# Ten places where the order of instructions is changed in a transformer layer on eight cores

**Trace summary.** How to read it: one execution, slowest core, us unless ns; L and a number is a source line. 1 busy time by engine, 2 the same in 40 slices (tenths; PEclk the granted TensorE clock), 3 DMA queues, 4 the chain that set the end, 5 groups by cost and what they waited for, 6 DMA issues and landing times.

```text
span 251.5 us, 5347 instructions; the slowest of 8 cores (249.8 to 251.5 us)
## 1 busy us (share of the span) xinstructions
PE 241.7 (96%) x1934; PEld 234.1 (93%) x1934; DVE 176.2 (70%) x393; ACT 149.0 (59%) x395; POOL 139.7 (56%) x150
## 2 busy tenths in 40 slices
PE   7799999999999999999999999998999999999995
PEld 7699979999999999999999989898999899999984
DVE  1667697778778688888977795799656775333374
ACT  2276898888887668668585593745455323333331
POOL 2345589888894626435344329786857834333320
PEclk9999999999999999999999999999999999999999
DMA  5999234255360000220200000231200001000001
GB/s 119 311 300 343 100 121 131 89 167 167 93 218 30 0 1 3 83 86 1 83 3 0 4 0 3 85 104 66 83 3 0 0 3 43 3 0 4 1 0 42
DMA packets 5786, 18.17 MB, mean 72 GB/s; under 512 B 896, under 2 KB 1408, under 8 KB 5632
## 3 DMA queue, kind: packets, MB, share of 16 engines
q1 hardware_dynamic: 5616, 17.84, 22.1%
q10 hardware_dynamic: 144, 0.00, 0.0%
HBM read 17.31 MB, written 0.52 MB: 71 GB/s over the span
## 4 chain that ended last, share of the span: by engine, by line
PE 64%; DVE 12%; POOL 11%; issue 8%; DMA 2%; ACT 2%; SPq 0%; POOLq 0%; DVEq 0%; ACTq 0%
PE ps_o L138 4%; PE ps_s L138 4%; PE ps_s L140 4%; PE ps_o L140 4%; PE ps_q L138 4%; PE ps_s L139 4%; PE ps_o L139 4%; PE ps_v L138 4%; POOL late_lo L1427 4%; PE ps_q L140 4%; PE ps_q L139 4%; PE ps_v L139 3%; PE ps_v L140 3%; PE ps_k L138 3%; PE ps_k L140 3%
## 5 line engine op out<-in xcount | busy, mean ns | idle before, releaser
L1436 POOL TENSOR_TENSOR wsum_lo<-wsum,wsum_hi 128x256 fp32r<-128x256 f32 (+1 forms) x24 | 22.3, 930 | 38.2 <-ACT wsum_hi L897 38.2
L1114 DVE TENSOR_REDUCE negmax<-ps_s 128x2 f32<-128x512 f32 x32 | 21.9, 688 | 15.6 <-PE ps_s L140 15.4
L1427 POOL TENSOR_TENSOR qk_lo<-raw_chunk,qk_hi 128x512 fp32r<-128x512 f32 x16 | 20.8, 1300 | 10.5 <-ACT qk_hi L857 10.5
L897 ACT CAST wsum_hi<-wsum 128x256 fp32r<-128x256 f32 (+1 forms) x24 | 11.5, 480 | 23.6 <-DVE wsum L1129 23.5
L1459 POOL TENSOR_TENSOR first_weighted<-glu,weightT 128x256 f32<-128x256 f32 x14 | 10.7, 768 | 25.9 <-DVE glu L1242 25.9
L880 ACT ACTIVATE probs<-ps_s,negmax 128x256 f32<-128x256 f32 x48 | 22.6, 476 | 3.3 <-DVE negmax L1114 3.3
L1427 POOL TENSOR_TENSOR vo_lo<-raw_chunk,vo_hi 128x512 fp32r<-128x512 f32 x16 | 20.8, 1301 | 4.4 <-ACT vo_hi L857 4.4
L1427 POOL TENSOR_TENSOR late_lo<-raw_chunk,late_hi 128x512 fp32r<-128x512 f32 x14 | 19.7, 1419 | 2.2 <-DVE chosen_by_rank L1207 2.2
L946 ACT CAST v_hi<-second_weighted 128x256 fp32r<-128x256 f32 x14 | 5.7, 409 | 23.7 <-POOL second_weighted L1459 22.7
L138 PE MATMUL ps_o<-values_hi,vo_hi 128*128 128x256 f32 x64 | 18.4, 288 | 0.3 <-POOL values_lo L1440 0.3
L138 PE MATMUL ps_s<-pair_hi 128*128 128x256 f32 x64 | 18.5, 288 | 0.0
(11 more groups left out here) (304 smaller groups left out, 1012.3 us busy)
## 6 DMA issues: line engine op xcount, KB each, us to landing
raw_chunk<-heads SPq DMA_DIRECT2D x15, 512.0 KB, 6.0
raw_chunk<-ffn SPq DMA_DIRECT2D x12, 512.0 KB, 3.9
mod_rest_sb<-mod_rest SPq DMA_DIRECT2D x1, 1024.0 KB, 11.8
x_sb<-x_tok SPq DMA_DIRECT2D x2, 256.0 KB, 4.4
mod_first_sb<-mod_first SPq DMA_DIRECT2D x1, 512.0 KB, 7.2
raw_chunk<-heads SPq DMA_DIRECT2D x2, 256.0 KB, 8.2
x2T<-x_chan SPq DMA_DIRECT2D x1, 512.0 KB, 12.6
yT<-y_out SPq DMA_DIRECT2D x4, 128.0 KB, 1.9
```

Of the source, the lines that this page charges most:

```text
L897: nc.scalar.copy(wsum_hi[:, columns(i)], flat[:, columns(i)]).then_inc(wsum_hi_ready, 1)
L1114: nc.vector.tensor_reduce(negmax[:, j * QT:(j + 1) * QT], ps_s[j][:].rearrange("p (q s) -> p q s", q=QT), AX.X, ALU.max, negate=True).then ...
L1427: nc.gpsimd.tensor_tensor(lo, source, hi.bitcast(F32), ALU.subtract).then_inc(w_lo_ready, 1)
L1436: nc.gpsimd.tensor_tensor(wsum_lo[:, columns(i)], flat[:, columns(i)], wsum_hi[:, columns(i)].bitcast(F32), ALU.subtract).then_inc(wsum_lo ...
```

**Timings so far.**

| what | before |
|---|---|
| median of 3 runs | 253.49 us |
| profiled execution, its time | 253.27 us |
| profiled execution, span of the slowest core | 251.5 us |
| TensorE busy | 241.7 us (96%), 1934 matmuls |
| VectorE busy | 176.2 us (70%) |
| ScalarE busy | 149.0 us (59%) |
| GpSimd busy | 139.7 us (56%) |
| granted TensorE clock | 0.998 to 1.0 on all cores |

**Reference program.**

```python
h = _layernorm(x) * (1 + ca) + sa
x = x + ga * attention(h, w_qkv, w_o)      # 16 heads of 128, values = einsum('bhqk,bhkd->bhkd', probs, v)
h = _layernorm(x) * (1 + cb) + sb
x = x + gb * ffn(h)

# ffn, for 256 tokens of width 256 per image, hidden width 896, 8 experts of rank 32, top 2:
logits = h @ Wg.T
rw, sel = top_k(softmax(logits), 2);  rw = rw / rw.sum(-1)
for k in range(2):
    mask = one_hot(sel[:, k], 8)
    x1 = h @ W1.T + lora(h, A1, B1, mask)
    x3 = h @ W3.T + lora(h, A3, B3, mask)
    x2 = silu(x1) * x3
    out += (x2 @ W2.T + lora(x2, A2, B2, mask)) * rw[:, k]
```

**Change tried.** Ten places get another order. No arithmetic is added, apart from a small activation (128x2, result unused) with Exp; the one with Silu moves. One of the two copies that spread the chosen experts over the ranks goes from VectorE to GpSimd.

```diff
@@ -72,7 +72,7 @@
         CHUNKS_OF_STEP[step].append(LATE_CHUNKS[n] if kind == "l" else ({"h": "head", "f": "ffn"}[kind], n))
 AFTER_STEPS = [LATE_CHUNKS[n] for n in range(1, LATE)]
-AFTER_IN_TILE = {2: AFTER_STEPS[1:3], 3: AFTER_STEPS[3:4], 4: AFTER_STEPS[4:5], 5: AFTER_STEPS[5:6], 6: AFTER_STEPS[6:]}
+AFTER_IN_TILE = {2: [], 3: AFTER_STEPS[3:4], 4: AFTER_STEPS[4:5], 5: AFTER_STEPS[5:6], 6: AFTER_STEPS[6:]}
 VECTOR_CHUNKS, POOL_AFTER_H_LO = AFTER_STEPS[1:2], AFTER_STEPS[2:3]
 
@@ -124,7 +124,7 @@
 MASKED = [(q, w, k) for q in range(NB) for w, k in MASK_ORDER[q]]
 
-ROUTE = 14
+ROUTE = 13
 
 
@@ -329,6 +329,7 @@
         xn2_ready, xn2T_ready = sem("xn2_ready"), sem("xn2T_ready")
         h2_ready, h2_hi_ready, h2_lo_ready = sem("h2_ready"), sem("h2_hi_ready"), sem("h2_lo_ready")
+        first_spread = sem("first_choice_spread")
         logits_ready, route, gap_ready, tanh_ready = sem("logits_ready"), sem("route"), sem("gap_ready"), sem("tanh_ready")
         mask_ready, maskT_ready, mask_step_ready = sem("mask_turned"), sem("maskT_ready"), sem("mask_step_ready")
@@ -605,6 +606,7 @@
             def turn_masks(q):
 
+                pe.wait_ge(first_spread, q + 1)
                 pe.wait_ge(route, ROUTE * (q + 1))
                 for k in range(2):
@@ -755,6 +757,7 @@
                     router(0)
                 if i == LAST_STEP_OF[0] + 8:
+                    lora_a(0, 0)
                     lora_a(0, 1)
                 if i >= 1:
@@ -765,8 +768,6 @@
                 if i == LAST_STEP_OF[0] + 3:
                     turn_residual(0)
-                if i == LAST_STEP_OF[0] + 7:
-                    lora_a(0, 0)
             turn_masks(0)
             up_base(0, 0)
@@ -782,6 +783,7 @@
                 if before:
                     up_first(b, 0)
+                    down_wide(b - 1, FT - 2)
                     down_low(b - 1, FT - 1)
                     up_first(b, 1)
@@ -824,7 +826,7 @@
                 up_lora(b, 6, 1)
                 if after:
-                    down(b, 5)
+                    down_low(b, 5)
             for f in range(FT - 3, FT):
                 down_low(NB - 1, f)
@@ -913,9 +915,9 @@
                 nc.scalar.activation(tanh_gap[:], gap[:], ACT.Tanh, scale=0.5).then_inc(tanh_ready, 1)
 
-            def copy_masks(q):
+            def copy_masks(q, choices=(0, 1)):
                 act.wait_ge(mask_ready, q + 1)
-                for k in range(2):
+                for k in choices:
                     nc.scalar.copy(masks[q][:, k].rearrange("p e s -> p (e s)"), ps_mask[:, k * ET * S:(k + 1) * ET * S]).then_inc(maskT_ready, 1)
 
@@ -962,6 +964,9 @@
             split_hi(("vo", 0))
             modulate(0, xnT, h32_ready)
+
+            act.wait_ge(consts_ready, 1)
+            nc.scalar.activation(table_probe[:], minus_half[:, 0:QT], ACT.Exp).then_inc(probe_ready, 1)
             split_pair_hi(0, 0)
             split_pair_hi(0, 1)
@@ -970,15 +975,19 @@
                 for n in SPLIT_EARLY[i]:
                     split_pair_hi(n, batches(n)[0])
-                if i < FULL:
+                if 0 < i < FULL:
                     for piece in todo[:1]:
                         split_hi(piece)
                 if i >= 2:
                     split_values_hi(i - 2)
+                if i == LAST_STEP_OF[0] + 7:
+                    split_h2_hi(0)
                 first, *others = batches(i)
                 exponentials(i, first)
                 for n in SPLIT_LATE[i]:
                     split_pair_hi(n, batches(n)[0])
+                if i == 0:
+                    split_hi(todo[0])
                 for j in others:
                     exponentials(i, j)
@@ -988,10 +997,11 @@
                 if i == LAST_STEP_OF[0] + 5:
                     modulate2(0)
-                if i == LAST_STEP_OF[0] + 6:
-                    split_h2_hi(0)
                 if i == LAST_STEP_OF[0] + 8:
                     tanh_of_gap(0)
+
+                    act.wait_ge(tanh_ready, 1)
+                    nc.scalar.activation(table_probe[:], tanh_gap[:], ACT.Silu).then_inc(probe_ready, 1)
                 late = todo[1:] if i < FULL else todo
                 if i >= FULL:
@@ -1001,18 +1011,16 @@
                 for piece in late[2:]:
                     split_hi(piece)
+            copy_masks(0, [0])
             split_values_hi(NSTEPS - 2)
-            copy_masks(0)
+            copy_masks(0, [1])
             copy_column_sums(NSTEPS - 1)
-            split_a_hi(0, [0, 1])
+            split_a_hi(0, [0])
             split_values_hi(NSTEPS - 1)
-
-            act.wait_ge(tanh_ready, 1)
-            nc.scalar.activation(table_probe[:], tanh_gap[:], ACT.Silu).then_inc(probe_ready, 1)
+            split_a_hi(0, [1])
             copy_weights(0)
             split_a_hi(0, [2, 3])
-            for piece in ffn_pieces(AFTER_STEPS[:1]):
-                split_hi(piece)
+            early = ffn_pieces(AFTER_STEPS[:3])
             for b in range(NB):
                 q, before, after = b + 1, b > 0, b + 1 < NB
@@ -1020,9 +1028,14 @@
                 if before:
                     split_a2_hi(b - 1)
+                else:
+                    split_hi(early[0])
                 silu_of(b, 1, 0)
                 split_v_hi(b, 0, 0)
                 silu_of(b, 0, 1)
+                if b == 0:
+                    for piece in early[1:]:
+                        split_hi(piece)
                 for f in range(2, FT):
                     split_v_hi(b, f - 2, 1)
@@ -1042,10 +1055,13 @@
                         for piece in ffn_pieces(AFTER_IN_TILE[f]):
                             split_hi(piece)
+                if not after:
+                    silu_of(b, FT - 1, 1)
                 split_v_hi(b, FT - 2, 1)
                 split_v_hi(b, FT - 2, 2)
                 split_v_hi(b, FT - 1, 0)
-                silu_of(b, FT - 1, 1)
+                if after:
+                    silu_of(b, FT - 1, 1)
             finish_tiles(NB - 1)
             split_a2_hi(NB - 1)
@@ -1167,7 +1183,7 @@
                                             ALU.subtract, ALU.mult).then_inc(xn2_ready, 1)
 
-            def routing(q, ops=range(ROUTE - 2)):
+            def routing(q, ops=range(ROUTE - 1)):
 
                 def over_experts(t):
@@ -1195,17 +1211,18 @@
                         nc.vector.tensor_reduce(best[k][:], ranked[k][:], AX.X, ALU.max).then_inc(route, 1)
                     elif what == 4:
+                        if k == 0:
+                            at_least(dve, first_spread, q)
                         nc.vector.tensor_tensor(onehot[k][:], ranked[k][:], over_experts(best[k]), ALU.is_equal).then_inc(route, 1)
                     else:
                         nc.vector.scalar_tensor_tensor(rest[:], onehot[0][:], -3.0e38, logits[:], ALU.mult, ALU.add).then_inc(route, 1)
 
-            def spread_choices(q):
+            def spread_second_choice(q):
 
                 dve.wait_ge(route, ROUTE * q + 12)
-                at_least(dve, weight_ready, q)
-                for k in range(2):
-                    nc.vector.tensor_copy(chosen[:, :, k, :].rearrange("p t (e r) -> p t e r", e=EXPERTS),
-                                          onehot[k][:].unsqueeze(3).broadcast_to([P, QT, EXPERTS, RANK])).then_inc(route, 1)
+                at_least(dve, mask_ready, q)
+                nc.vector.tensor_copy(chosen[:, :, 1, :].rearrange("p t (e r) -> p t e r", e=EXPERTS),
+                                      onehot[1][:].unsqueeze(3).broadcast_to([P, QT, EXPERTS, RANK])).then_inc(route, 1)
 
             def step_of_masks(q):
@@ -1324,11 +1341,16 @@
                 if i >= 2:
                     weigh_values(i - 2)
-                for j in batches(i):
+                if since == 4:
+                    statistics2(0)
+                maximum(i, batches(i)[0])
+                if i in (2, FULL + 1):
+                    split_values_lo(i - 2)
+                for j in batches(i)[1:]:
                     maximum(i, j)
                 for n in SPLIT_EARLY[i]:
                     split_pair_lo(n, batches(n)[0])
-                if 2 <= i < POOL_VALUES + 2:
+                if 2 <= i < POOL_VALUES + 2 and i not in (2, FULL + 1):
                     split_values_lo(i - 2)
                 if since == 3:
@@ -1347,15 +1369,13 @@
                         split_pair_lo(n, 1)
                 if since == 8:
-                    spread_choices(0)
+                    spread_second_choice(0)
                 for j in others or [first]:
                     weigh_rows(i, j)
                 if i == 1:
                     copy_modulation()
-                if i == FULL:
+                if i == FULL + 2:
                     gates()
-                if since == 3:
-                    statistics2(0)
                 if since == 6:
                     routing(0, range(0, 2))
@@ -1363,11 +1383,11 @@
             mask_a(0, 0)
             mask_a(0, 1)
+            step_of_masks(0)
             weigh_values(NSTEPS - 1)
```

(39 more changed lines are left out.)

**Effect.** Faster: a run takes 0.94% less time than it did.

The changed kernel takes 251.14 us (median of 4 runs, 250.9 to 251.61), and the kernel before, measured along with it, 253.49 us. The ratio is 0.9906, with a 95% interval of 0.9892 to 0.9921. So it is faster by 0.9%, some 2.4 us, close to the 250.8 us that was forecast. All medians here are of fast runs: one of the four of the kernel before (276.59 us) and one of the five of the kernel with GpSimd's piece held back (274.98 us) fell in a slow state of the chip and are left out.

What follows compares the result with a forecast made beforehand. TensorE was taken to bound the kernel. Removed waits of 2.8 us plus 0.9 us of refill gave 3.7 us; less 1.0 us for new waits, a net gain of 2.7 us, so 250.8 us, range 249.3 to 252.6 us.

Steps and rivals of the forecast that it cites:

- What bounds the kernel: Whole kernel: TensorE bounds it, busy 241.7 of 251.5 us, and waits only in short gaps where the change acts.
- The earlier weight pieces: Late weight pieces, split earlier: they sit in idle time of ScalarE and carry no term.
- mask spread: End of the routing: one of two copies on GpSimd removes half of VectorE's work there; 0.4 of 0.7 us counted.
- Refill: Matmul after each TensorE wait: 0.11 us more lost, estimated at 0.9 us for some eight events.
- The waits that were to go: Six longest mid-kernel and end waits of TensorE's list, 3.2 us together; 2.8 us of it counted as removed.
- The one on the normalised rows of image 1: Second image's normalised rows: statistics2 moved ahead of v_lo removes all of a 0.4 us wait.
- the later down_wide: Tile 5: down_wide after the next image's first up-projection removes all of a 0.5 us wait.
- The last tile: Last tile: gate, product and weighting before the older splits remove all of a 0.6 us wait.
- Those of values_lo: Attention steps: values_lo ahead of a second maximum removes 0.6 us of 0.7 us in two waits.
- New waits: Behind the moves, such as the maximum behind statistics2 or ScalarE's splits of v: 1.0 us taken back, an estimate.
- The way to end slower: Attention steps: statistics2 and values_lo before maxima delay the softmax, waits over 1 us, time 254.5 us; slower had chance 0.05.

**Why the prediction was right.**

**What bounds the kernel.** The claim was that TensorE bounds it, busy 241.7 us of a 251.5 us span, and that only its short waits can be won. It held: TensorE's busy time is the same after (241.6 us), and the median time fell from 253.49 to 251.14 us, a ratio of 0.9906 (0.9892 to 0.9921). The forecast was 250.8 us. That it came so close is in part luck: the forecast removed 3.7 us of waits and took back 1.0 us for new ones. By the starts of the matmuls the stalls that went or shrank add up to some 4.5 us and the new or longer ones to 1.7 us, so both terms were too small, and the errors cancelled.

**The main cause of the gain** lies behind the attention steps. On core 1, where both executions start alike, the distance from the first column sum (a head's weights summed over the queries) to the last matmul fell by 2.81 us: the attention steps grew by 0.41 us, the stretch from the masks of the chosen experts of image 0 to those of image 1 shrank by 2.24 us, and the rest by 0.98 us. The largest single part is the earlier splitting of the late weight pieces into high and low parts. With them alone put back, the kernel took 252.44 us, half of the gain lost (a ratio of 0.9952 to before, 0.9936 to 0.9968), and the stretch between the masks grew by 1.57 us.

**"The earlier weight pieces sit in idle time of ScalarE and carry no term."** This step failed. That they sit in idle time is true: ScalarE's five pieces ran in one block of 2.69 us at 153.3 us, where it had stood idle 3.35 us before, until a product came from GpSimd. The changed kernel, then the kernel before:

```profile
153.30 2.69 ACT L859 CAST late_hi<-raw_chunk 128x512 fp32r<-128x512 f32 x5
```

```profile
156.93 0.41 ACT L946 CAST v_hi<-second_weighted 128x256 fp32r<-128x256 f32 x1 [3.35 <-POOL second_weighted L1459]
161.82 2.70 DVE L1236 TENSOR_TENSOR late_lo<-raw_chunk,late_hi 128x512 fp32r<-128x512 f32 x2 [0.98 <-ACT late_hi L857]
167.63 0.16 DVE L1180 COPY logits<-ps_s 128x16 f32<-128x16 f32 x1
```

But another engine had waited for them. Before, VectorE stood idle 0.98 us for their high parts, just ahead of the routing of image 1. It then split two pieces and two tiles of v next to GpSimd's subtractions, at 1.5 us for one tile of v instead of 0.42 us, and read the logits at 167.63 us, when TensorE had computed them at about 165 us. After the change it read them at 164.53 us, as soon as they were there. With only VectorE's two pieces put back, and ScalarE's still early, the stall at the masks was 0.18 us and the stretch 0.17 us longer. So the early high parts and the new order of GpSimd's pieces hold about 1.4 us of the 1.57 us. A term that the forecast put at nothing was the largest one.

**"GpSimd takes one of two copies of the mask spread: 0.4 us."** TensorE's stall ahead of the masks of image 1 went whole, 0.88 us by the starts of the matmuls, but not for this reason. With both copies on VectorE again, and the pieces as changed, the kernel took 250.82 us and TensorE had no wait on the chosen experts. The stretch between the masks was even 0.1 us shorter than in the changed kernel, so the copy on GpSimd is worth nothing. With the pieces put back and the copy left on GpSimd, 0.72 us of the stall returned.

**Refill, 0.11 us for each wait.** This term was too small. The list of waits counts idle time to a modelled end. By the starts of the matmuls (0.117 us apart when nothing holds them) the wait listed with 0.72 us cost 0.88 us, one with 0.56 us cost 0.72 us, and the matmul after the latter came 0.11 us late on top. In four of the seven waits that the forecast counted TensorE lost 0.26 to 0.27 us more than the list says, the delay of the next matmul included, not 0.11 us. Several stalls of 0.2 to 0.3 us did not stand in the list at all, among them one on a late weight piece (0.24 us), which also went.

**The waits that were to go.** The one on the normalised rows of image 1 went (0.58 us by the starts), but 0.44 us of it returned with the weight pieces put back, so the earlier statistics alone don't carry it. In that run GpSimd split two pieces ahead of the inverse deviation of the rows, and VectorE waited 1.28 us for it instead of 0.59 us. The wait that the later down_wide (the full-width part of a tile's down-projection) was to remove went whole (0.62 us). The last tile gave 0.41 us of its 0.72 us, not all: in the new order VectorE weights and adds before it splits the tile's first-choice v, so that split ran from 239.01 to 239.43 us and TensorE's matmul started at 239.49 us. Those of values_lo, the low part of a head's values, went too (0.57 to 0.14, 0.50 and 0.42 to nothing). But part of it only moved on. TensorE now came earlier to a column sum whose low part GpSimd had not finished: one step behind the 0.42 us it stalls 0.31 us where it did not before, and at 70.8 us 0.38 instead of 0.18 us.

**New waits, 1.0 us taken back.** Such waits came, but not where they were looked for (the softmax behind the statistics, ScalarE's splits of v), and they were larger. Besides the two column sums three stand early in the steps with one image: 0.49, 0.41 and 0.26 us. The second and third follow from the gate arithmetic, which was moved two steps on, where it fills 1.36 us of VectorE: with the gates put back alone the kernel took 250.13 us, a ratio of 0.9855 (0.9822 to 0.9888) to before, and both stalls were gone. The first follows from a collision. VectorE reached values_lo 0.87 us earlier than before, GpSimd's subtraction stood 0.28 us earlier, and values_lo fell under nearly all of it: 1.28 us instead of 0.71. With the subtraction held back values_lo took 0.42 us, but the next operation met it and the kernel stayed at 251.08 us. Together the moves in the attention steps lose: with all of them undone the kernel took 250.54 us and the distance fell by 0.69 us. That loss is the gates': with them alone undone the distance fell by 0.74 us.

**The way to end slower** (statistics and values_lo ahead of the maxima delay the softmax by over 1 us in several steps) didn't occur: from the first column sum on, no stall of core 1 after the change is longer than 0.49 us.

What stays open: how the 1.4 us divide between ScalarE's early splits and GpSimd's later piece; which moves hold the 0.98 us behind the masks of image 1, as none of those (down_wide, the order of the last tile) was undone by itself; and what the two table-load probes, the small activations that load a function table early, are worth, since they were not run alone. The traces show little for them. From the first query product to the first column sum, where the Exp probe stands, 15.9 us pass in both kernels. The Silu probe loads its table in the changed kernel at 141.77 us, and the stall ahead of the column sum behind it is 0.23 us against 0.27 us before.

**What to carry to other kernels.**

Work that is moved into the idle time of an engine off the critical path is not free of effect: ask which engine waits for its result, and what stands behind that wait. When a wait is removed, every engine but one arrives earlier at the next step, and may now meet an operation of another engine that it used to miss; so look at the three or four steps behind it, and put small arithmetic that nobody needs yet into a step with slack. Count stalls from start to start of the matmuls, as the list of waits leaves out a part of each and most of the short ones.

**What the runs showed of the hardware.**

A subtraction of VectorE with both operands in SBUF (128x256, fp32) takes 0.41 to 0.42 us alone. When a subtraction of GpSimd had begun before it, it ended 0.28 us after GpSimd's end, however long that was: 1.28 us (from 87.24 to 88.52 us, GpSimd until 88.24 us) in the changed kernel, 0.71 us (from 88.11 to 88.82 us, GpSimd until 88.54 us) in the kernel before. A scaling from SBUF to SBUF (128x256, one tensor and a value for each partition) was held in the same way when it met a GpSimd subtraction, 1.17 us instead of 0.35 us. The low-part subtraction with one operand in PSUM (128x512) was not held: 0.68 us at 82.17 us in the changed kernel, with GpSimd's subtraction from 81.59 to 82.89 us beside it. GpSimd's own operation took 1.28 to 1.30 us in each case. The Trainium skill says in "SBUF — State Buffer", section "Who interferes with whom", that a VectorE instruction with two SBUF inputs contends with a GpSimd instruction that reads SBUF, and that the later one is blocked until the earlier one ends. The trace agrees, with the times of the subtractions just given.
